# Norms and the last feed-forward: the inverse root of the variance as a power on GpSimd, in place of ScalarE's square root and VectorE's reciprocal

### What is the reference?

```python
def _layernorm(x, axis=-1, eps=1e-05):
    m = jnp.mean(x, axis=axis, keepdims=True)
    v = jnp.var(x, axis=axis, keepdims=True)
    return (x - m) / jnp.sqrt(v + eps)

def rmsnorm(x):
    var = jnp.mean(jnp.square(x), axis=-1, keepdims=True)
    return x * jax.lax.rsqrt(var + 1e-06)

def bitlinear(x, w, b):
    xn = rmsnorm(x)
    xq = xn + jax.lax.stop_gradient(activation_quant(xn) - xn)
    wq = w + jax.lax.stop_gradient(weight_quant(w) - w)
    return jnp.einsum('bsi,oi->bso', xq, wq) + b

# the last feed-forward, on the normalised x
h = bitlinear(x, w1, b1)
h = jax.nn.gelu(h, approximate=False)
return bitlinear(h, w2, b2)

x = x + _L0_attn_ref(_layernorm(x, axis=-1), ...)
x = x + _L0_xattn_ref(_layernorm(x, axis=-1), ...)
...
x = x + _L3_ffn_ref(_layernorm(x, axis=-1), L3_ffn_w1, L3_ffn_b1, L3_ffn_w2, L3_ffn_b2)
```

### What was edited?

`Norm` has a GpSimd part: it fills a tile with -0.5, waits for the variance, and raises the variance to that power; ScalarE's square root and VectorE's reciprocal go, and the Newton step stays. ScalarE loads only the stage's own table, at its start. GpSimd does its part of the norm ahead of the stage's preparation. In the last feed-forward the root of each group moves from ScalarE's end of a loop body to GpSimd, between the scaling of group g+2 and the adding of group g's rows.

```diff
@@ -281,26 +281,29 @@
 
     def __init__(self, p, ctx, name, again=None, table=ACT.Exp):
         self.p, self.again, self.table, self.rounds = p, again, table, 2 if again else 1
-        self.a, self.b, self.var, self.y, self.h, self.mean, self.root, self.veps = (
-            sb(p, ctx, f"{name}_norm_{k}", [128, B]) for k in ("a", "b", "var", "y", "h", "mean", "root", "veps"))
-        self.steps, self.var_ready, self.root_ready = (p.count_of(n) for n in ("norm_steps", "norm_variance_ready", "norm_root_ready"))
+        self.a, self.b, self.var, self.y, self.h, self.mean, self.half, self.veps = (
+            sb(p, ctx, f"{name}_norm_{k}", [128, B]) for k in ("a", "b", "var", "y", "h", "mean", "half", "veps"))
+        self.steps, self.var_ready, self.root_ready, self.half_ready = (
+            p.count_of(n) for n in ("norm_steps", "norm_variance_ready", "norm_root_ready", "norm_half_ready"))
 
     def scalar(self, act):
-        nc = self.p.nc
-        nc.scalar.preload_act_table(ACT.Sqrt)
+        self.p.nc.scalar.preload_act_table(self.table)
+
+    def gpsimd(self, pool):
+        g = self.p.nc.gpsimd
+        g.memset(self.half[:], -0.5).then_inc(self.half_ready.sem, 1)
+        pool.wait_ge(*self.half_ready.at(0, 1))
         for r in range(self.rounds):
-            act.wait_ge(*self.var_ready.at(0, r + 1))
-            nc.scalar.activation(self.root[:], self.veps[:], ACT.Sqrt).then_inc(self.root_ready.sem, 1)
-        nc.scalar.preload_act_table(self.table)
+            pool.wait_ge(*self.var_ready.at(0, r + 1))
+            g.tensor_tensor(self.y[:], self.veps[:], self.half[:], ALU.pow).then_inc(self.root_ready.sem, 1)
 
     def vector(self, dve):
         p, v, then = self.p, self.p.nc.vector, Chain(dve, self.steps)
-        a, b, var, y, h, mean, root, veps = self.a, self.b, self.var, self.y, self.h, self.mean, self.root, self.veps
+        a, b, var, y, h, mean, veps = self.a, self.b, self.var, self.y, self.h, self.mean, self.veps
 
         def inverse_root(out, r):
 
             dve.wait_ge(*self.root_ready.at(0, r + 1))
-            then(v.reciprocal(y[:], root[:]))
             then(v.tensor_tensor(h[:], y[:], veps[:], ALU.mult))
             then(v.scalar_tensor_tensor(h[:], h[:], -0.5, y[:], ALU.mult, ALU.mult))
             then(v.scalar_tensor_tensor(out[:], h[:], 1.5, y[:], ALU.add, ALU.mult))
@@ -333,6 +336,7 @@
         self.steps.base += self.done
         self.var_ready.base += self.rounds
         self.root_ready.base += self.rounds
+        self.half_ready.base += 1
 
 
 def norm_rows(p, name, again=None, table=ACT.Exp, gpsimd=None, tensor=None, scalar=None, vector=None):
@@ -347,8 +351,12 @@
                 if scalar:
                     scalar(act)
 
-            if gpsimd:
-                block.gpsimd(gpsimd)
+            @block.gpsimd
+            def _(pool):
+                norm.gpsimd(pool)
+                if gpsimd:
+                    gpsimd(pool)
+
             if tensor:
                 block.tensor(tensor)
 
@@ -3047,7 +3057,7 @@
     (xn_ready, q_steps, xn_scaled, qT_psum, qT_ready, h_psum, h_in, h_ready, sums_ready, am_ready, ms_in, root_ready, tail, q2_steps,
      t_psum, t_ready, y_psum, x_done, added_steps) = p.plan(
         xn_ready=G, quantise_steps=5, xn_scaled=G, xnT_psum=1, xnT_ready=1, h_psum=G, relu_ready=G, h_ready=G, squares_ready=G,
-        max_ready=G, variance_ready=1, root_ready=1, tail_steps=5, quantise_2_steps=G, t_psum=G, pt_ready=G, y_psum=1,
+        max_ready=G, variance_ready=1, root_ready=1, tail_steps=4, quantise_2_steps=G, t_psum=G, pt_ready=G, y_psum=1,
         x_done=1, added_steps=G)
     stored = p.count_of("out_stored")
     prep, prep_sum, prep_psum, prep_steps = p.plan(stage_prepared=0, weight_sums_ready=0, product_psum=0, weight_steps=0)
@@ -3060,9 +3070,9 @@
         most, scale, back = t("most", [128, G]), t("scale", [128, G]), t("back", [128, G])
         xqT = t("xqT", [128, GT], BF16)
         pre, h, junk = t("pre", [128, G, F]), t("h", [128, 2, G, F]), t("junk", [128, F])
-        ss, most2, veps, root, rs, scale2, back2 = (t(k, [128, G]) for k in ("ss", "most2", "veps", "root", "rs", "scale2", "back2"))
+        ss, most2, veps, rs, scale2, back2 = (t(k, [128, G]) for k in ("ss", "most2", "veps", "rs", "scale2", "back2"))
         hqT = t("hqT", [128, 2, CH * S], BF16)
-        carry = t("carry", [128, 1])
+        carry, half = t("carry", [128, 1]), t("half", [128, G])
 
         def weight_sums(pe):
             pe.wait_ge(*prep.at(0, 1))
@@ -3121,16 +3131,24 @@
                     pool.wait_ge(*added_steps.at(g, G))
                     nc.gpsimd.tensor_tensor(rows_of_x(p, g, 0, G), rows_of_x(p, g, 0, G), y[:], ALU.add).then_inc(x_done.sem, 1)
 
+                def roots(g):
+                    pool.wait_ge(*ms_in.at(g, 1))
+                    nc.gpsimd.tensor_tensor(rs[:], veps[:], half[:], ALU.pow).then_inc(root_ready.sem, 1)
+
                 def body(g, a, left):
                     if left >= 2:
                         normalised(g + 2)
                         scaled(g + 2)
+                    if left:
+                        roots(g + 1)
                     add_rows(g)
 
+                nc.gpsimd.memset(half[:], -0.5)
                 normalised(0, True)
                 scaled(0)
                 normalised(1)
                 scaled(1)
+                roots(0)
                 for g in range(NG):
                     body(g, g % 2, NG - 1 - g)
 
@@ -3195,10 +3213,6 @@
                     nc.scalar.activation(h[:, a, b, :], pre[:, b, :], ACT.Gelu).then_inc(h_ready.sem, 1)
                     act.wait_ge(*h_ready.at(g, b + 1))
                     nc.scalar.activation(junk[:], h[:, a, b, :], ACT.Square, accum_out=ss[:, b:b + 1]).then_inc(sums_ready.sem, 1)
-
-                def take_root(g):
-                    act.wait_ge(*ms_in.at(g, 1))
-                    nc.scalar.activation(root[:], veps[:], ACT.Sqrt).then_inc(root_ready.sem, 1)
 
                 def copy_h(g, b):
                     act.wait_ge(*t_psum.at(g, b + 1))
@@ -3218,14 +3232,11 @@
                     copy_h(g, 3)
                     if left >= 2:
                         copy_in(g + 2)
-                    if left:
-                        take_root(g + 1)
 
                 copy_in(0)
                 for b in range(G):
                     gelu(0, 0, b)
                 copy_in(1)
-                take_root(0)
                 run_ahead(act, body)
 
             @block.vector
@@ -3261,7 +3272,6 @@
 
                     then = Chain(dve, tail, g)
                     dve.wait_ge(*am_ready.at(g, G))
-                    then(v.reciprocal(rs[:], root[:]))
                     then(v.tensor_tensor(most2[:], most2[:], rs[:], ALU.mult))
                     then(v.tensor_scalar(most2[:], most2[:], 1e-5, None, ALU.max))
                     then(v.reciprocal(scale2[:], most2[:]))
```

### What does the profiler show before the change?

The page is one execution under the profiler, slowest core; times in us unless marked ns, Lnnn a source line. Parts: engine busy times, 40 slices in busy tenths (PEclk is TensorE's granted clock), DMA queues, the critical chain, the costliest instruction groups (busy, mean ns, idle before and its releaser), DMA issues. The chain is left out here.

```text
span 2777.6 us, 58678 instructions
## 1 busy us (share of the span) xinstructions
PE 2225.6 (80%) x16936; PEld 1417.4 (51%) x16940; DVE 2088.1 (75%) x6540; ACT 1560.3 (56%) x6701; POOL 807.5 (29%) x1100
## 2 busy tenths in 40 slices
PE   5999899989998974396508888998868888899845
PEld 2555455557775553296504444555435554466624
DVE  6888799988886767654636667888878888577677
ACT  4777566653333431053207996777447776566557
POOL 2111323300000001775676652111345554000022
PEclk9999899999998975598859998999889999999977
DMA  6300100000000013186411000000000000000000
GB/s 201 140 1 1 35 14 22 23 1 1 0 1 1 0 57 134 52 275 194 152 48 39 1 1 24 17 16 8 1 1 2 2 1 1 31 16 15 1 8 23
DMA packets 58492, 108.45 MB, mean 39 GB/s; under 512 B 11728, under 2 KB 15376, under 8 KB 58000
## 3 DMA queue, kind: packets, MB, share of 16 engines
q1 hardware_dynamic: 40848, 72.28, 7.7%
q0 software_dynamic: 8192, 16.79, 2.1%
q10 hardware_dynamic: 9216, 16.78, 1.6%
HBM read 61.77 MB, written 44.04 MB: 38 GB/s over the span
## 5 line engine op out<-in xcount | busy, mean ns | idle before, releaser
L741 ACT ACTIVATE L3a_probs<-L3a_scored,L3a_nmax 128x128 f32<-128x128 f32 x512 | 198.9, 389 | 78.0 <-POOL L3a_nmax L566 74.0
L1223 ACT ACTIVATE L0x_probs<-bank,L0x_nmax 128x128 f32<-128x128 f32 x512 | 180.1, 377 | 85.3 <-DVE L0x_nmax L1251 84.5
L1223 ACT ACTIVATE L0a_probs<-bank,L0a_nmax 128x128 f32<-128x128 f32 x512 | 180.1, 378 | 62.3 <-DVE L0a_nmax L1257 58.0
L1223 ACT ACTIVATE L2x_probs<-bank,L2x_nmax 128x128 f32<-128x128 f32 x512 | 180.2, 377 | 58.2 <-DVE L2x_nmax L1257 55.8
L2624 ACT ACTIVATE L2a_probs<-bank,L2a_nmax 128x128 f32<-128x128 f32 x512 | 180.0, 424 | 23.9 <-DVE L2a_nmax L2667 18.4
L612 PE MATMUL bank<-L3a_kmask,L3a_qT 128*128 128x512 f32 x256 | 138.1, 622 | 18.7 <-POOL L3a_kmask L584 18.5
L2541 POOL TENSOR_TENSOR L2a_vmask<-L2a_v,L2a_temperature 128x512 f32<-128x512 f32 x128 | 131.0, 1047 | 70.4 <-PE bank L2558 63.6
L2930 ACT ACTIVATE L3x_probs<-bank,L3x_nmax 128x128 f32<-128x128 f32 x256 | 91.8, 390 | 98.7 <-DVE L3x_nmax L2973 98.7
L1840 POOL DMA_INDIRECT slot_x<-L1f_xn_all,L1f_rows x128 | 124.0, 969 | 79.0 <-DVE L1f_rows L2056 40.4
L1545 ACT ACTIVATE L0f_relu<-bank 128x512 f32<-128x512 f32 x128 | 75.7, 597 | 120.5 <-PE bank L1499 120.5
L1850 POOL DMA_INDIRECT L1f_got<-slot_y,L1f_rows x128 | 123.1, 962 | 68.2 <-issue 37.5
(11 more groups left out here) (681 smaller groups left out, 6300.7 us busy)
## 6 DMA issues: line engine op xcount, KB each, us to landing
slot_x<-zeros SPq DMA_DIRECT2D x64, 256.0 KB, 3.5
L1f_x_in<-slot_x SPq DMA_DIRECT2D x64, 256.0 KB, 3.7
slot_y<-L1f_y ACTq DMA_DIRECT2D x64, 256.0 KB, 2.9
L1f_keys_w<-L_ffn_keys SPq DMA_DIRECT2D x8, 512.0 KB, 9.6
L1f_values_w<-L_ffn_values SPq DMA_DIRECT2D x8, 512.0 KB, 10.4
x_res<-x SPq DMA_DIRECT2D x4, 512.0 KB, 5.9
w_L_ffn_W<-L_ffn_W SPq DMA_DIRECT2D x2, 1024.0 KB, 6.0
L0x_ctxT<-ctx_T SPq DMA_DIRECT2D x8, 256.0 KB, 2.7
```

Source lines behind the costliest of these rows:

```text
L741: done = nc.scalar.activation(probs[:, u % 4, batch(c)], src[:, batch(c)], ACT.Exp, bias=nmax[:, b, h:h + 1], accum_out=rsum[:, b, h:h + 1])
L1223: done = nc.scalar.activation(probs[:, u % 4, batch(c)], S_BANK[j][:, batch(c)], ACT.Exp, bias=nmax[:, b, h:h + 1], accum_out=rsum[:, b, h ...
```

### How long did it take before?

| what | value |
|---|---|
| time, median of 3 runs | 2772.98 us (2770.57 to 2775.06) |
| the profiled execution, its time and its span | 2779.28 us, 2777.6 us |
| TensorE matmul busy | 2225.6 us (80%) |
| VectorE busy | 2088.1 us (75%) |
| ScalarE busy | 1560.3 us (56%) |
| GpSimd busy | 807.5 us (29%) |

### What was predicted before the run?

Serial VectorE chains at the twelve stage starts were taken to bound; 13P + 1 with P 1.1 us gave some 15 us, less 1 us in the last loop: 2787 us, slower, range 2776 to 2812.

### Did it help?

Run time went up by 2.4%.

The changed kernel took 2844.36 us (median of 4 runs, 2839.53 to 2846.03) against 2774.02 us for the kernel before (2770.57 to 2779.01): slower, ratio 1.0241, 95% interval 1.0226 to 1.0257. That is 70 us, where 14 were forecast, and outside the range.

A forecast was written before the change was run, and what follows sets the result against it.

The forecast's parts named there:

- its chain: Start of each of the twelve stages: a serial chain through VectorE sets the end; other engines wait for the first normalised rows.
- the price of one power: Each root's GpSimd power, 32 elements a partition: P estimated at 1.1 us, five times a 0.22 us product taken as floor.
- The sum around it: Twelve stage starts: the four 16-head attention stages plus the others' 9P - 4, together 13P + 1, some 15 us.
- 13P: Stage starts: P, the duration of one GpSimd power, counted 13 times; with 1 us added, some 15 us.
- the root that the sum put at nothing: Start of the one stage that waits for weight products: left out of the sum of stage starts.
- 9P - 4: Starts of the stages other than the four 16-head attention ones, without the one waiting for weight products: their summed growth.
- What moves at the stage starts: Four attention stages: preparation starts behind the power, first normalisation about 1.4 + P later in three, 0.7 + P in one.
- The scaling beside the clearing: 16-head attention stages: a VectorE scaling took 2.89 us beside GpSimd's 3.51 us clearing (0.17 us in L0f); that wait goes.
- The loop of the last feed-forward: Last feed-forward: two 1.28 us table loads leave ScalarE each group, little gained; reciprocal at most 0.2 us a group, 1 us total.
- the prediction's rival: Last feed-forward's loop: ScalarE does bound it, so 2.56 us in seven groups returns 18 us, for 2770 us.

### Why was the prediction nearly right in its chain and wrong in its size?

**The main cause.** The change makes the kernel 70 us slower because GpSimd's power of 128x32 values takes 5.43 us and VectorE, whose chain sets nearly every stage's start, stands idle until it is done (5.62 us at the start of stage L0x). It replaces 0.65 us (0.30 us of waiting for ScalarE's square root and a reciprocal of 0.35 us). There are 14 such roots in twelve stages. With a 0.24 us product in its place the kernel took 2773.4 us, as fast as before (ratio 0.999, interval 0.9978 to 1.0003); with the power done twice it took 2924.9 us in one run, another 81.

**The step that failed: the price of one power.** The prediction had no row of a power. It took a product of 16 elements a partition, 0.22 us, and multiplied it by five, 1.1 us. The power takes 5.43 us for 32 elements a partition and 1.02 us for 4. The product of 32 elements takes 0.24 us, so the power costs 23 times as much and not five times. The product's row was a floor, as the prediction said, but nothing in it bounded the power from above. By the prediction's own sum, 13 powers above 2773 us, the end of the range at 2812 us allowed a power of 3.0 us and no more; it should have reached as far as the unknown did.

**The sum around it: close, with one root left out.** The prediction counted 13 of the 14 roots as being in series, plus about 1 us for what moves, less 1 us in the loop: 13P, where P is the price of one power. With 5.43 us for P this gives 71 us and 2844 us, and 2844.4 us was measured. That it fits to a microsecond is luck. In the traces the starts grew by 74.5 us, where 13P + 1 is 71.6, and the loop gave back 1.3. The 3 us between are the root that the sum put at nothing, in stage L2f, whose feed-forward waits for a product of its weights: that wait took up 1.84 us, and the start still grew by 3.11. Executions of the kernel before lay between 2766 and 2782 us (19 runs), so the times cannot show such a term. Nine roots in seven other stages were put at 9P - 4. At P less 0.6 us each, the price that the prediction gives, they would be 9P - 5.4, and it does not say where the difference is from; they grew by 44.9 us, which is 9P - 4.

**What moves at the stage starts: right.** GpSimd now does the power ahead of its preparation (clearing a buffer, building masks), and in four attention stages the first normalisation waits for the last step of that, or in one of them (L3a) for a ScalarE step right behind it. The forecast was 1.4 us + P later in three stages and 0.7 us + P in the fourth: with 5.43 us that is 6.8 and 6.1, and the traces have 6.81, 6.77, 6.79 and 6.11. With a short product in the power's place these stages were 1.6, 1.6, 1.6 and 0.9 us later, so the order itself has a price, but a small one.

**The scaling beside the clearing: right.** A VectorE scaling of 128x32 values took 2.89 us while GpSimd cleared 128x4096, and takes 0.17 us now that the clearing comes later. The Trainium skill, page "SBUF — State Buffer", section "Who interferes with whom", says that a `tensor_scalar` in VectorE's two-port mode and a GpSimd instruction hold a port pair against each other for a whole instruction, while two SBUF inputs collide only with a GpSimd instruction that reads SBUF. The trace agrees: the scaling ended 0.04 us behind the clearing (296.82 and 296.78 us), and the two-input steps of the Newton refinement that now run beside the clearing, which reads no input (305.53 to 306.4 us), take 0.19 us each, as they do in stage L0f without it. What a GpSimd instruction that reads does to them, no run here shows. The shorter scaling gave nothing back, because the end of the preparation, and not the scaling, releases the stage.

**The loop of the last feed-forward: right.** The prediction expected little of relieving ScalarE there, some 1 us. Two table loads of 1.28 us and a square root left ScalarE in every group, and a group went from 12.35 to 12.12 us, about the one reciprocal of 0.17 us with its handoff. The loop runs from VectorE's scaling through quantising, transposes, ScalarE's copies and GELUs, the second product and back to VectorE; ScalarE did the table loads while that chain was on VectorE, and now spends the time waiting: 1.91 us for VectorE's scaling ahead of the first GELU, before none, and 2.11 us for the transposes, before 1.42. With the loop changed alone the kernel took 2775.1 us, ratio 1.0002 (0.9988 to 1.0015): the 18 us that the prediction's rival gave for a loop bound by ScalarE are not there. The 1.3 us that the trace shows are too few for the times.

### What carries over to other kernels?

A step in a serial chain is priced by its own latency on the engine that takes it over, and the engine that it relieves counts only if it was the one waited for: here ScalarE lost 41 us of work, and the kernel 70 us. When the operation that moves has no row in any trace, take the width of the range from how little is known of it, write the sum in terms of that one price, and ask at which price the change breaks even (here 13P against nothing: only a power of practically no length; with a product of 0.24 us in its place the kernel was as fast as before). Whether the power can be taken at all depends on its size and on what waits for it: in the loop, at 4 elements a partition and done 3.4 us before its result was needed, its 1.02 us cost nothing that the runs show.

### What did the runs show of the hardware?

GpSimd's power takes 5.43 us for 128x32 values and 1.02 us for 128x4, and as long at a second execution right behind the first (5.42 us). A line through the two sizes, an estimate as no third size was run, has 0.39 us of fixed time and 0.158 us for each element of a partition. Products on the same engine, the longer one from the timeline of the kernel before:

```profile
308.14 1.04 POOL L1058 TENSOR_TENSOR L0x_kmask<-L0x_kT,L0x_scaled_mask 128x512 f32<-128x512 f32 x1 [3.15 <-PE bank L1094]
```

With 0.24 us for 128x32 this gives 1.7 ns for each further element, so the power's price for an element is more than 90 times a product's. The Trainium skill, page "GPSIMD Engine Reference", section "Elementwise — side-by-side cycle accounting", gives 4497 ns for an add of 2048 elements, 2.2 ns an element with its fixed time. Here the product of 128x512 took 2.0 ns an element and the add of 128x512 in the last feed-forward (1.27 us) 2.5, on either side of it; the power is far above all three.
